# Set-up of a graph kernel on eight cores: constants waited for one by one, masked adjacency made by selects in the first Householder steps

## The chip, the cores and the metric

The kernel runs on the eight cores of one Trainium2 chip. Each core holds 8 of the 64 graphs; the matrix work on the adjacency is the same on every core. No core speaks to another. The metric is the device time in microseconds (us) of the slowest core, and the median of several runs is compared. Engines are named as in the profile: PE is TensorE, DVE VectorE, ACT ScalarE, POOL GpSimd, SP SyncE.

## The reference

The input is x (64 graphs, 128 nodes, 128 features) and one 128x128 adjacency `adj`. Four layers follow, each added to its input and normalised over the features:

```
x = layernorm(x + L0(x, adj))   # two graph convolutions relu(adj @ (x @ W + b)), then LSTMs over windows of 1 to 4 nodes
x = layernorm(x + L1(x, adj))   # L = D^-1/2 (diag(deg) - adj) D^-1/2;  U = eigh(L);  U @ MLP(U.T @ x)
x = layernorm(x + L2(x, adj))   # diag(adj) @ x W0 + triu(adj, 1) @ x W1 + tril(adj, -1) @ x W2 + bias
x = layernorm(x + L3(x, adj))   # causal attention; adj is added to the scores
```

In L1, `deg = sum(adj, 0) + sum(adj, 1) - diagonal(adj)`. L2 needs the adjacency cut into its diagonal, its upper and its lower part; L3 needs it with a very negative number above the diagonal.

## The kernel before

All of it is written out by hand: one block of instructions per engine, in the order in which the engine runs them, with semaphores (`wait_ge`, `then_inc`) between engines. There is no planner.

The work of one core goes through these stages.

1. Set-up, to 10.12 us. POOL makes the constants (L422 to L443): nine memsets, three iotas, six affine selects (an affine select keeps or replaces elements by a condition on row and column). They raise the semaphore `const_ready`, or `consts_set` where only POOL waits. SP loads adj first (L246), then everything else. DVE (L795 to L827) makes row and column sums of adj, the degrees, the normalised Laplacian `lap`, the start of the matrix pair `BQ` and the first pivot row `xrow`. PE transposes adj (L483), spreads the degree scaling over the rows (L485), transposes `lap` (L487) and spreads the first row (L490). POOL raises the degrees to the power -1/2 (L446). DVE's helper `step` counts each of its instructions on `e_vec` and waits for it before the next one.
2. Householder reduction to tridiagonal form, 126 steps (DVE L853 to L915), to 287.6 us. In step k, ACT sums the squares of the pivot row (L305; from step 63 on DVE does), POOL takes the root by a pow (L461), DVE works out the reflection (L878 to L908) and updates both matrices (L846, L850). DVE's L891 waits for the pow. Convolutions of layer L0 and transposes of weights are placed between the steps on PE and ACT.
3. Eigenvalues on DVE beside the LSTM, then the eigenvectors, then the rest of layers L1 to L3, to the end.

In the set-up POOL also cuts the transposed adjacency `adjT` into three parts, `adj3T` (L447 to L454): a product with `ident`, a product with `below`, two subtractions. A select makes `mask` from adj (L455). PE waits for all this at L674, after the eigenvectors. The order around the change is thus set by POOL's own queue and by the counts on `const_ready` (6 at L481 and L795), `e_vec` and `e_pool`.

Of the kernel before, what the change touches and what calls it, by code (L numbers as in the profile page):

```python
# [16 lines left out]
ALU = mybir.AluOpType  # L17
# [4 lines left out]
N = 128  # L22
# [10 lines left out]
NEG = -1e30  # L33
TINY = 1e-30
SPLIT = 1e-10
ZERO = 1e-8
LEAST = 1e-17
# [15 lines left out]
def build(nc, x, adj, Wg0, bg0, Wg1, bg1, Wih, Whh, bih, bhh, W1, b1, W2, b2, W3, b3, Wqkv, Wo, out):  # L53
# [3 lines left out]
    with ExitStack() as ctx:  # L57
        sbuf = lambda name, shape: ctx.enter_context(nc.sbuf_tensor(name, shape, F32))
# [4 lines left out]
        ident, ones, below, beside = (sbuf(n, [N, N]) for n in ("ident", "ones", "below", "beside"))  # L63
        iota_f, from_end = sbuf("iota_f", [N, N]), sbuf("from_end", [N, N])
        half_ident, off_diag = sbuf("half_ident", [N, N]), sbuf("off_diag", [N, N])
        iota_p = sbuf("iota_p", [N, 1])
        nhalf = sbuf("nhalf", [N, GB])

        adj_sb, adjT = sbuf("adj_sb", [N, N]), sbuf("adjT", [N, N])
        adj3T = sbuf("adj3T", [N, 3 * N])  # L70
        mask = sbuf("mask", [N, N])
# [12 lines left out]
        least_col, half_col = sbuf("least_col", [N, 1]), sbuf("half_col", [N, 1])  # L84
# [74 lines left out]
        consts_set, const_ready = sem("consts_set"), sem("const_ready")  # L159
# [261 lines left out]
        def _(pool):  # L421
            for t, val in ((ident, 0.0), (beside, 0.0), (below, 1.0), (ones, 1.0), (nhalf, -0.5), (least_col, LEAST),  # L422
                           (half_col, 0.5), (half_ident, 0.0), (off_diag, 1.0)):
                pool.memset(t[:, :], val).then_inc(consts_set, 1)
            pool.iota(iota_f[:, :], pattern=[[1, N]], base=0, channel_multiplier=0,
                      allow_small_or_imprecise_dtypes=True).then_inc(const_ready, 1)
# [4 lines left out]
            pool.wait_ge(consts_set, 9)  # L431
            pool.affine_select(out=ident[:, :], in_=ident[:, :], compare_op=ALU.not_equal, fill=1.0, base=0,
                               pattern=[[-1, N]], channel_multiplier=1).then_inc(const_ready, 1)
            pool.affine_select(out=below[:, :], in_=below[:, :], compare_op=ALU.is_gt, fill=0.0, base=0,
                               pattern=[[-1, N]], channel_multiplier=1).then_inc(const_ready, 1)
            pool.affine_select(out=beside[:, :], in_=beside[:, :], compare_op=ALU.not_equal, fill=SPLIT, base=-1,
                               pattern=[[-1, N]], channel_multiplier=1).then_inc(consts_set, 1)
            pool.wait_ge(consts_set, 10)
            pool.affine_select(out=beside[:, :], in_=beside[:, :], compare_op=ALU.not_equal, fill=SPLIT, base=1,
                               pattern=[[-1, N]], channel_multiplier=1).then_inc(const_ready, 1)  # L440
            for t, fill in ((half_ident, 0.5), (off_diag, 0.0)):
                pool.affine_select(out=t[:, :], in_=t[:, :], compare_op=ALU.not_equal, fill=fill, base=0,
                                   pattern=[[-1, N]], channel_multiplier=1).then_inc(const_ready, 1)  # L443

            pool.wait_ge(e_vec, 5)
            pool.tensor_tensor(hs[:, 4:5], hs[:, 3:4], nhalf[:, 0:1], ALU.pow).then_inc(e_pool, 1)  # L446
            pool.wait_ge(e_vec, 6)  # L447
            pool.tensor_tensor(adj3T[:, 0:N], adjT[:, :], ident[:, :], ALU.mult).then_inc(e_pool, 1)
            pool.tensor_tensor(adj3T[:, N:2 * N], adjT[:, :], below[:, :], ALU.mult).then_inc(e_pool, 1)
            pool.wait_ge(e_pool, 3)  # L450
            pool.tensor_tensor(adj3T[:, 2 * N:3 * N], adjT[:, :], adj3T[:, 0:N], ALU.subtract).then_inc(e_pool, 1)
            pool.wait_ge(e_pool, 4)
            pool.tensor_tensor(adj3T[:, 2 * N:3 * N], adj3T[:, 2 * N:3 * N], adj3T[:, N:2 * N], ALU.subtract)\
                .then_inc(e_pool, 1)  # L454
            pool.affine_select(out=mask[:, :], in_=adj_sb[:, :], compare_op=ALU.is_ge, fill=NEG, base=0,  # L455
                               pattern=[[-1, N]], channel_multiplier=1).then_inc(e_pool, 1)


            for k in range(NSTEP):
                pool.wait_ge(sumsq_done, k + 1)  # L460
                pool.tensor_tensor(norm2[:, :], sumsq4[:, :], half_col[:, :], ALU.pow).then_inc(norm_done, 1)  # L461

# [17 lines left out]
        def _(pe):  # L480
            pe.wait_ge(const_ready, 6)  # L481
            pe.wait_ge(ld_adj, 16)
            pe.transpose(bank[0][:, 0:N], adj_sb[:, :], ident[:, :]).then_inc(e_ten, 1)  # L483
            pe.wait_ge(e_vec, 9)
# [189 lines left out]
            pe.wait_ge(e_pool, 6)  # L674
# [110 lines left out]
        def _(v):  # L785
            n = [0]

            def step(ins):

                n[0] += 1  # L790
                ins.then_inc(e_vec, 1)
                v.wait_ge(e_vec, n[0])


            v.wait_ge(const_ready, 6)  # L795
            v.wait_ge(ld_adj, 16)
            step(v.tensor_reduce(hs[:, 0:1], adj_sb[:, :], AX.X, ALU.add))
            step(v.scalar_tensor_tensor(lap[:, :], adj_sb[:, :], 1.0, ident[:, :], ALU.mult, ALU.mult,
# [16 lines left out]
            step(v.tensor_tensor(lap[:, :], lap[:, :], bank[0][:, 0:N], ALU.add))  # L815
            step(v.scalar_tensor_tensor(Bm, lap[:, :], 0.5, beside[:, :], ALU.mult, ALU.add))
# [874 lines left out]
```

## Time and profile before

| | us |
|---|---|
| median of 3 runs (447.66 to 449.04) | 448.1 |
| the profiled execution | 448.78 |
| its span, slowest core (core 2) | 446.7 |
| DVE busy | 417.5 (93%) |
| PE busy | 246.0 (55%) |
| ACT busy | 163.3 (37%) |
| POOL busy | 89.5 (20%) |

The span runs from the first to the last instruction of a core. Busy time of different engines overlaps. A DVE share of 93% is a mean over stages: it is higher in the Householder steps and lower in the set-up.

### The profile page before, as it was taken

What the parts mean: (1) busy time and instruction counts of PE and PEld (TensorE: products, weight loads), DVE (VectorE), ACT (ScalarE), POOL (GpSimd) and SP (SyncE); (2) the same over time, 40 slices, a digit from 0 to 9 for tenths busy, and PEclk for the clock granted to TensorE, in tenths of its full rate; (3) what the DMA queues carried; (4) which work ended last, traced back from release to release, by engine and by line L of the source; (5) the groups of instructions that cost most, each with busy time, mean ns of one, the idle gap of its engine ahead of it and who ended that gap; (6) DMA issues with size and microseconds to landing.
All of it is one profiled execution on the core that took longest, in us unless ns stands there. A gap on an engine that the chain in (4) does not pass through costs nothing.

```text
span 446.7 us, 6580 instructions; the slowest of 8 cores (444.4 to 446.7 us)
## 1 busy us (share of the span) xinstructions
PE 246.0 (55%) x1026; PEld 194.6 (44%) x1026; DVE 417.5 (93%) x3317; ACT 163.3 (37%) x744; POOL 89.5 (20%) x169
## 2 busy tenths in 40 slices
PE   3345555555554344444232332369787675488994
PEld 1234334444442233323222222227676575477883
DVE  5999999999999999999999999999889999995986
ACT  2343343443444344333323233265435332005435
POOL 5222222222222222222322232200000000010222
PEclk9999999999999999999999999996778996599999
DMA  6500000000000000000000000000000000000001
GB/s 181 138 2 0 1 2 0 1 1 1 1 1 2 1 1 1 0 1 1 1 2 1 1 1 1 1 1 0 1 1 0 2 1 0 1 1 1 1 1 48
DMA packets 5151, 4.50 MB, mean 10 GB/s; under 512 B 466, under 2 KB 4084, under 8 KB 5108
## 3 DMA queue, kind: packets, MB, share of 16 engines
q1 hardware_dynamic: 5108, 4.08, 3.5%
q14 instruction: 35, 0.29, 0.2%
q8 instruction: 8, 0.13, 0.1%
HBM read 3.56 MB, written 0.52 MB: 9 GB/s over the span
## 4 chain that ended last, share of the span: by engine, by line
DVE 75%; PE 11%; POOL 6%; issue 4%; ACT 3%; POOLq 0%; DVEq 0%; ACTq 0%
DVE xrow L915 7%; DVE hc L891 6%; DVE junk_v L908 6%; POOL norm L461 5%; DVE hc L906 4%; DVE BQ L846 4%; PE bank L603 4%; DVE BQ L850 4%; DVE zt L874 3%; DVE hc L900 3%; ACT junk_a L305 3%; DVE terms L1126 2%; DVE dxs L881 2%; DVE upd L912 2%; DVE polys L1131 2%
## 5 line engine op out<-in xcount | busy, mean ns | idle before, releaser
L570 PE MATMUL bank<-BQ,prod 128*128 128x127 f32 (+62 forms) x252 | 86.9, 442 | 154.2 <-DVE zt L874 154.2
L570 PEld LDWEIGHTS bank<-BQ,prod 128*128 128x128 f32 x252 | 63.1, 311 | 182.6 <-DVE zt L874 181.5
L461 POOL TENSOR_TENSOR norm<-sumsq,half_col 128x1 f32<-128x1 f32 x126 | 72.6, 576 | 206.6 <-ACT junk_a L305 112.1
L307 ACT ACTIVATE junk_t<-xrow 128x126 f32<-128x126 f32 (+62 forms) x126 | 31.2, 247 | 79.0 <-DVE xrow L915 78.9
L603 PE MATMUL bank<-hid,WihT 128*128 128x128 f32 (+3 forms) x144 | 44.1, 469 | 10.8 <-DVE hid L991 9.8
L305 ACT ACTIVATE junk_a<-xrow 128x127 f32<-128x127 f32 (+62 forms) x63 | 17.8, 283 | 81.0 <-DVE xrow L915 79.9
L603 PEld LDWEIGHTS bank<-hid,WihT 128*128 128x128 f32 x144 | 32.7, 252 | 19.3 <-DVE hid L991 11.3
L341 ACT ACTIVATE gates<-bank,b_col 128x128 f32<-128x128 f32 (+3 forms) x72 | 27.2, 426 | 27.6 <-PE bank L610 21.2
L850 DVE SCALAR_TENSOR_TENSOR BQ<-xrow,upd,BQ 128x127 f32<-128x127 f32 (+62 forms) x126 | 35.3, 280 | 0.0
L915 DVE SCALAR_TENSOR_TENSOR xrow<-xrow,hc,bank 128x127 f32<-128x127 f32 (+62 forms) x126 | 35.3, 280 | 0.0
L846 DVE SCALAR_TENSOR_TENSOR BQ<-xrow,upd,BQ 128x127 f32<-128x127 f32 (+62 forms) x126 | 35.2, 279 | 0.0
L908 DVE SCALAR_TENSOR_TENSOR junk_v<-bank,hc,xrow 128x127 f32<-128x127 f32 (+62 forms) x126 | 35.0, 278 | 0.0
L891 DVE SCALAR_TENSOR_TENSOR hc<-norm,hc,sumsq 128x1 f32<-128x1 f32 x126 | 27.7, 220 | 5.7 <-POOL norm L461 1.0
L881 DVE SCALAR_TENSOR_TENSOR dxs<-BQ,xrow 128x127 f32<-128x127 f32 (+62 forms) x126 | 27.4, 218 | 0.0
L309 ACT ACTIVATE sumsq<-sumsq 128x1 f32<-128x1 f32 x126 | 24.5, 195 | 0.0
L307 ACT ACTIVATION_READ_ACCUMULATOR junk_t<-xrow 128x1 f32 x126 | 23.5, 186 | 0.0
L626 PE MATMUL bank<-ident 128*128 128x128 f32 x128 | 19.1, 302 | 7.4 <-DVE rpoly L1251 7.3
L470 POOL TENSOR_TENSOR es<-es,nhalf 128x1 f32<-128x1 f32 x1 | 0.6, 585 | 108.8 <-DVE gam L1344 108.8
L610 PE MATMUL bank<-hprev,WhhT 128*128 128x128 f32 (+2 forms) x96 | 17.8, 335 | 7.1 <-DVE hprev L991 7.1
L1126 DVE TENSOR_TENSOR terms<-wnat,polys 128x64 f32<-128x64 f32 x96 | 21.1, 220 | 0.4
L626 PEld LDWEIGHTS bank<-ident 128*128 128x128 f32 x128 | 17.9, 218 | 7.9 <-DVE rpoly L1251 7.5
L874 DVE SCALAR_TENSOR_TENSOR zt<-BQ,xrow 128x127 f32<-128x127 f32 (+47 forms) x95 | 20.9, 220 | 0.0
(411 smaller groups left out, 696.5 us busy)
## 6 DMA issues: line engine op xcount, KB each, us to landing
xs<-in_x SPq DMA_DIRECT2D x2, 256.0 KB, 3.6
out<-wnat SPq DMA_DIRECT2D x4, 128.0 KB, 2.0
W_sb<-in_L_gnn_W SPq DMA_DIRECT2D x1, 192.0 KB, 2.8
Wqkv_sb<-in_L_gnn_Wqkv SPq DMA_DIRECT2D x1, 192.0 KB, 3.1
Wg_sb<-in_L_gnn_Wg SPq DMA_DIRECT2D x2, 64.0 KB
W_sb<-in_L_gnn_W SPq DMA_DIRECT2D x2, 64.0 KB, 2.8
adj_sb<-in_adj SPq DMA_DIRECT2D x1, 64.0 KB, 1.8
Wo_sb<-in_L_gnn_Wo SPq DMA_DIRECT2D x1, 64.0 KB, 2.9
```

The source lines that it names most:

```text
L307: act.activation(junk_t[:, q + 1:N], xrow[k % 2][:, q + 1:N], ACT.Square, accum_out=tail[:, :])
L461: pool.tensor_tensor(norm2[:, :], sumsq4[:, :], half_col[:, :], ALU.pow).then_inc(norm_done, 1)
L570: pe.matmul(bank_y[k % 2][:, q:N], prod[:, z:z + 1].broadcast_to([N, N]), BQ[:, 0, q:N], start=True, stop=True)\
L603: mm = pe.matmul(out_k[k].rearrange("p (b w) -> p b w", w=nw), WihT[:, 4 * (p - 1) + gate, :], windows(p, L, s), start=True, stop=s == 0)
L626: pe.matmul(bank[spare][:, 0:N], ident[:, :], ident[:, :], start=True, stop=True)
L846: return own(v.scalar_tensor_tensor(Q[:, k + 1:N], x_q, upd[:, 1:2], Q[:, k + 1:N], ALU.mult, ALU.add))
L850: v.scalar_tensor_tensor(Bm[:, k + 1:N], x_q, upd[:, 0:1], Bm[:, k + 1:N], ALU.mult, ALU.add)\
L874: v.scalar_tensor_tensor(zt[:, q:N], Q[:, q:N], gamma if rescale else 1.0, x_q, ALU.mult, ALU.mult, accum_out=prod[:, z:z + 1]).then_inc(w ...
L881: own(v.scalar_tensor_tensor(dxs[:, q:N], Bm[:, q:N], 1.0, x_q, ALU.mult, ALU.mult, accum_out=prod[:, 0:1]))
L891: at_bv = own(v.scalar_tensor_tensor(minus_bv, norm2[:, :], half_turned, sumsq[:, :], ALU.mult, ALU.subtract))
L908: at_step = own(v.scalar_tensor_tensor(junk_v[:, q:N], y, minus_c, x_q, ALU.mult, ALU.mult, accum_out=step_y))
L915: v.scalar_tensor_tensor(nxt[:, q:N], x_q, step_y, y, ALU.mult, ALU.add).then_inc(x_ready, 1)
```

## The change

- POOL makes `ident` first and reports it alone; then the other constants, in another order. `const_ready` now counts to 11.
- The constant `below` and its memset and select are gone.
- DVE starts after the load of adj; it waits for `ident` (`const_ready` 1) after its first instruction, and for all constants (11) before L816. PE waits for 1 before the first transpose and for 2 (`ones`) before L485. POOL waits for 11 before its pow.
- The two products and two subtractions that made `adj3T` are gone. Three affine selects make its parts, one each behind the pow of steps 1, 2 and 3; the select that makes `mask` stands behind the pow of step 0. PE's wait on `e_pool` falls from 6 to 5.

```diff
@@ gpsimd: constants
-            for t, val in ((ident, 0.0), (beside, 0.0), (below, 1.0), (ones, 1.0), (nhalf, -0.5), (least_col, LEAST),
-                           (half_col, 0.5), (half_ident, 0.0), (off_diag, 1.0)):
-                pool.memset(t[:, :], val).then_inc(consts_set, 1)
-            pool.iota(iota_f[:, :], pattern=[[1, N]], base=0, channel_multiplier=0,
-                      allow_small_or_imprecise_dtypes=True).then_inc(const_ready, 1)
+            pool.memset(ident[:, :], 0.0).then_inc(consts_set, 1)
+            pool.wait_ge(consts_set, 1)
+            pool.affine_select(out=ident[:, :], in_=ident[:, :], compare_op=ALU.not_equal, fill=1.0, base=0,
+                               pattern=[[-1, N]], channel_multiplier=1).then_inc(const_ready, 1)
+            pool.memset(beside[:, :], 0.0).then_inc(consts_set, 1)
+            pool.memset(half_ident[:, :], 0.0).then_inc(consts_set, 1)
+            pool.memset(off_diag[:, :], 1.0).then_inc(consts_set, 1)
+            for t, val in ((ones, 1.0), (nhalf, -0.5), (least_col, LEAST), (half_col, 0.5)):
+                pool.memset(t[:, :], val).then_inc(const_ready, 1)
+            pool.wait_ge(consts_set, 4)
+            pool.affine_select(out=beside[:, :], in_=beside[:, :], compare_op=ALU.not_equal, fill=SPLIT, base=-1,
+                               pattern=[[-1, N]], channel_multiplier=1).then_inc(consts_set, 1)
             pool.iota(iota_p[:, :], pattern=[[0, 1]], base=0, channel_multiplier=1,
                       allow_small_or_imprecise_dtypes=True).then_inc(const_ready, 1)
             pool.iota(steps_f[:, :], pattern=[[1, PTS]], base=1, channel_multiplier=0,
                       allow_small_or_imprecise_dtypes=True).then_inc(const_ready, 1)
-            pool.wait_ge(consts_set, 9)
...
-            pool.wait_ge(consts_set, 10)
+            pool.wait_ge(consts_set, 5)
             pool.affine_select(out=beside[:, :], in_=beside[:, :], compare_op=ALU.not_equal, fill=SPLIT, base=1,
                                pattern=[[-1, N]], channel_multiplier=1).then_inc(const_ready, 1)
+            pool.iota(iota_f[:, :], pattern=[[1, N]], base=0, channel_multiplier=0,
+                      allow_small_or_imprecise_dtypes=True).then_inc(const_ready, 1)
             for t, fill in ((half_ident, 0.5), (off_diag, 0.0)):
                 pool.affine_select(out=t[:, :], in_=t[:, :], compare_op=ALU.not_equal, fill=fill, base=0,
                                    pattern=[[-1, N]], channel_multiplier=1).then_inc(const_ready, 1)
+            pool.wait_ge(const_ready, 11)
@@ gpsimd: behind the constants, and the steps
             pool.wait_ge(e_vec, 5)
             pool.tensor_tensor(hs[:, 4:5], hs[:, 3:4], nhalf[:, 0:1], ALU.pow).then_inc(e_pool, 1)
-            pool.wait_ge(e_vec, 6)
-            pool.tensor_tensor(adj3T[:, 0:N], adjT[:, :], ident[:, :], ALU.mult).then_inc(e_pool, 1)
-            pool.tensor_tensor(adj3T[:, N:2 * N], adjT[:, :], below[:, :], ALU.mult).then_inc(e_pool, 1)
-            pool.wait_ge(e_pool, 3)
-            pool.tensor_tensor(adj3T[:, 2 * N:3 * N], adjT[:, :], adj3T[:, 0:N], ALU.subtract).then_inc(e_pool, 1)
-            pool.wait_ge(e_pool, 4)
-            pool.tensor_tensor(adj3T[:, 2 * N:3 * N], adj3T[:, 2 * N:3 * N], adj3T[:, N:2 * N], ALU.subtract)\
-                .then_inc(e_pool, 1)
-            pool.affine_select(out=mask[:, :], in_=adj_sb[:, :], compare_op=ALU.is_ge, fill=NEG, base=0,
-                               pattern=[[-1, N]], channel_multiplier=1).then_inc(e_pool, 1)
+            def select(i):
+                if i == 0:
+                    pool.affine_select(out=mask[:, :], in_=adj_sb[:, :], compare_op=ALU.is_ge, fill=NEG, base=0,
+                                       pattern=[[-1, N]], channel_multiplier=1).then_inc(e_pool, 1)
+                    return
+                out = adj3T[:, (i - 1) * N:i * N]
+                kept, sign = ((ALU.is_equal, 1), (ALU.is_gt, 1), (ALU.is_gt, -1))[i - 1]
+                pool.affine_select(out=out, in_=adjT[:, :], compare_op=kept, fill=0.0, base=0,
+                                   pattern=[[-sign, N]], channel_multiplier=sign).then_inc(e_pool, 1)
             for k in range(NSTEP):
                 pool.wait_ge(sumsq_done, k + 1)
                 pool.tensor_tensor(norm2[:, :], sumsq4[:, :], half_col[:, :], ALU.pow).then_inc(norm_done, 1)
+                if k < 4:
+                    select(k)
@@ tensor
-            pe.wait_ge(const_ready, 6)
+            pe.wait_ge(const_ready, 1)
             pe.wait_ge(ld_adj, 16)
             pe.transpose(bank[0][:, 0:N], adj_sb[:, :], ident[:, :]).then_inc(e_ten, 1)
+            pe.wait_ge(const_ready, 2)
             pe.wait_ge(e_vec, 9)
...
-            pe.wait_ge(e_pool, 6)
+            pe.wait_ge(e_pool, 5)
@@ vector
-            v.wait_ge(const_ready, 6)
             v.wait_ge(ld_adj, 16)
             step(v.tensor_reduce(hs[:, 0:1], adj_sb[:, :], AX.X, ALU.add))
+            v.wait_ge(const_ready, 1)
             step(v.scalar_tensor_tensor(lap[:, :], adj_sb[:, :], 1.0, ident[:, :], ALU.mult, ALU.mult,
...
             step(v.tensor_tensor(lap[:, :], lap[:, :], bank[0][:, 0:N], ALU.add))
+            v.wait_ge(const_ready, 11)
             step(v.scalar_tensor_tensor(Bm, lap[:, :], 0.5, beside[:, :], ALU.mult, ALU.add))
```

## Rows read from the trace of the kernel before

**Rows 1.** Spans of the cores: microseconds, then mean granted TensorE clock.

```profile
core 2: 446.7 us, clock 0.952
...
core 7: 444.4 us, clock 0.953
```

**Rows 2.** Stretches of core 2: length, busy us and instructions per engine, clock, DMA.

```profile
3.47:10.12 6.65, 3.05 (x8) 1.45 (x8) 4.92 (x26) 0.27 (x2) 2.99 (x8) 1.00 0.86 229
...
20.90:287.60 266.70, 119.95 (x383) 90.02 (x383) 261.14 (x2411) 98.37 (x562) 70.13 (x122) 1.00 0.00 1
```

**Rows 3.** Waits, 0 to 10.2 us: who waited, for whom, total, times, longest.

```profile
DVE hs L797 <- POOL beside L439: 3.5, 1, 3.5
```

**Rows 4.** Load of adj: issue (start, duration), time and us to landing.

```profile
0.80 0.38 SPq L246 DMA_DIRECT2D adj_sb<-in_adj  x1
...
adj_sb<-in_adj SPq DMA_DIRECT2D x1, 64.0 KB, 1.8
```

**Rows 5.** Timeline of POOL in the set-up: start, duration, line, operation.

```profile
0.80 0.20 POOL L424 MEMSET ident<- 128x128 f32 x1 [0.29 <-POOLq L1677]
...
2.71 0.29 POOL L436 TENSOR_SCALAR_AFFINE_SELECT beside<-beside 128x128 f32<-128x128 f32 x1
3.14 0.29 POOL L439 TENSOR_SCALAR_AFFINE_SELECT beside<-beside 128x128 f32<-128x128 f32 x1
...
3.63 0.29 POOL L442 TENSOR_SCALAR_AFFINE_SELECT off_diag<-off_diag 128x128 f32<-128x128 f32 x1
...
4.94 0.56 POOL L446 TENSOR_TENSOR hs<-hs,nhalf 128x1 f32<-128x1 f32 x1 [1.02 <-DVE hs L803]
5.46 0.46 POOL L448 TENSOR_TENSOR adj3T<-adjT,ident 128x128 f32<-128x128 f32 x1
...
6.94 0.45 POOL L453 TENSOR_TENSOR adj3T<-adj3T 128x128 f32<-128x128 f32 x1
```

**Rows 6.** Timeline of DVE and PE in the set-up.

```profile
3.47 0.29 DVE L797 TENSOR_REDUCE hs<-adj_sb 128x1 f32<-128x128 f32 x1 [3.47 <-POOL beside L439]
...
3.79 0.29 DVE L798 SCALAR_TENSOR_TENSOR lap<-adj_sb,ident 128x128 f32<-128x128 f32 x1
...
5.21 0.35 DVE L805 SCALAR_TENSOR_TENSOR lap<-ident,hs,adj_sb 128x128 f32<-128x128 f32 x1
5.60 0.33 DVE L807 SCALAR_TENSOR_TENSOR hs<-hs 128x1 f32<-128x1 f32 x1
5.97 0.44 DVE L808 TENSOR_SCALAR deg_row<-ident,hs 128x128 f32<-128x128 f32 x1
...
6.46 0.79 PE L485 MATMUL bank<-deg_row,ones 128*128 128x128 f32 x2 [2.51 <-DVE deg_row L808]
7.37 0.29 DVE L811 TENSOR_TENSOR lap<-lap,bank 128x128 f32<-128x128 f32 x1 [0.43 <-PE bank L485]
...
8.61 0.29 DVE L816 SCALAR_TENSOR_TENSOR BQ<-lap,beside 128x128 f32<-128x128 f32 x1
...
9.79 0.29 DVE L827 COPY xrow<-bank 128x128 f32<-128x128 f32 x1 [0.41 <-PE bank L490]
```

**Rows 7.** Single lines: durations in ns (min/median/max), first and last start in us.

```profile
L893 DVE SCALAR_TENSOR_TENSOR inv_gam<-hc,norm x95: 150/153/160, 11.3 to 287.0; 128x1 f32<-128x1 f32 x95
...
L1492 DVE TENSOR_SCALAR UT<-UT,sg x1: 287/287/287, 408.1 to 408.1; 128x128 f32<-128x128 f32 x1
```

**Rows 8.** Householder steps 1 to 3: timeline of POOL and DVE around the pow.

```profile
12.97 0.62 POOL L461 TENSOR_TENSOR norm<-sumsq,half_col 128x1 f32<-128x1 f32 x1 [1.81 <-ACT junk_a L305]
...
14.08 0.22 DVE L891 SCALAR_TENSOR_TENSOR hc<-norm,hc,sumsq 128x1 f32<-128x1 f32 x1 [0.47 <-DVE hc L885]
...
15.86 0.61 POOL L461 TENSOR_TENSOR norm<-sumsq,half_col 128x1 f32<-128x1 f32 x1 [2.26 <-ACT junk_a L305]
...
16.54 0.22 DVE L891 SCALAR_TENSOR_TENSOR hc<-norm,hc,sumsq 128x1 f32<-128x1 f32 x1
18.34 0.68 POOL L461 TENSOR_TENSOR norm<-sumsq,half_col 128x1 f32<-128x1 f32 x1 [1.87 <-ACT junk_a L305]
```

More of the change, by code:

```diff
@@ L60, in build @@
         bank = [ctx.enter_context(nc.psum_tensor(f"bank{i}", [128, 512], F32)) for i in range(8)]
-        ident, ones, below, beside = (sbuf(n, [N, N]) for n in ("ident", "ones", "below", "beside"))
+        ident, ones, beside = (sbuf(n, [N, N]) for n in ("ident", "ones", "beside"))
         iota_f, from_end = sbuf("iota_f", [N, N]), sbuf("from_end", [N, N])
@@ L430, in _ @@
                       allow_small_or_imprecise_dtypes=True).then_inc(const_ready, 1)
-            pool.wait_ge(consts_set, 9)
[L432 to L437, printed above, removed]
-            pool.wait_ge(consts_set, 10)
+            pool.wait_ge(consts_set, 5)
             pool.affine_select(out=beside[:, :], in_=beside[:, :], compare_op=ALU.not_equal, fill=SPLIT, base=1,
                                pattern=[[-1, N]], channel_multiplier=1).then_inc(const_ready, 1)
+            pool.iota(iota_f[:, :], pattern=[[1, N]], base=0, channel_multiplier=0,
+                      allow_small_or_imprecise_dtypes=True).then_inc(const_ready, 1)
             for t, fill in ((half_ident, 0.5), (off_diag, 0.0)):
```

## The prediction

> **What bounds the kernel now.** I read the spans of the cores first [rows 1]: the profiled execution took 448.78 us, its slowest core spans 446.7 us, so 2.08 us lie outside the span; the quickest core spans 444.4 us. One kernel on eight cores thus spreads by 2.3 us in one execution, and the time is that of the slowest. The sum below is made against 448.78 us. That is 0.68 us above 448.1 us, the median of the three runs shown, and I forecast the median, so I take the gain off 448.1.
>
> The stretches come next [rows 2]. From 20.90 to 287.60 us VectorE (DVE) is busy 261.14 of 266.70 us: the Householder steps are a chain of DVE instructions, and nothing in them is shortened by the change. In the set-up, 3.47 to 10.12 us, it is busy only 4.92 of 6.65 us, and before 3.47 us it does nothing. The set-up is a serial chain as well (a row sum, a transpose, degrees, a scaling, a transpose, the first pivot row): each instruction waits for the one before, so a microsecond gained there moves everything after it. What ends the first idle time is in the view of waits [rows 3]: the first DVE instruction (L797) waited 3.5 us, to the last select of `beside` (L439), which raises `const_ready` to 6.
>
> **Part 1: the wait at the start.** L797 starts at 3.47 us. It needs only the matrix adj. Its load was issued at 0.80 us and landed 1.8 us later [rows 4]: 2.60 us. After the change L797 waits for that alone. L798 and the transpose L483 need `ident` too. Its memset stays first on GpSimd (POOL), at 0.80 us; a select that depends on the instruction before it starts 0.43 us after that one's start (L439 at 3.14 after L436 at 2.71) and takes 0.29 us [rows 5], so even with that spacing `ident` stands at 0.80 + 0.43 + 0.29 = 1.52 us, over a microsecond ahead of adj. What is late next is therefore the load. A release costs 0.03 to 0.05 us (L439 ends at 3.43, L797 starts at 3.47 [rows 5, 6]), so L797 starts at about 2.65 us: a gain of 3.47 - 2.65 = 0.82 us. The load is the first in SyncE's queue, and the change moves no DMA and nothing past a DMA; POOL issues none. Bounds: the landing is rounded, and a release may cost nothing or 0.1 us, which makes the term 0.70 to 0.90.
>
> The waits added are met long before. POOL has in its new order 8 memsets, 5 selects and 3 iotas between 0.80 us and the pow, where it had 9, 6 and 3 that ended at 3.63 + 0.29 = 3.92 us [rows 5]. Hence they end no later than about 3.9 us even with two more gaps of some 0.15 us, and L446, the pow, cannot start before DVE has made its input: 4.94 - 0.82 = 4.12 us. Behind POOL's new wait for `const_ready` 11 stands that pow, and L807 waits for it; margin 0.2 us or more. DVE's new wait for 11 stands before L816, at 8.61 - 0.82 us or a little before: met. TensorE's (PE's) wait for `ones` stands before L485: met. Where DVE waits for two things in the trace (L807, 5.60, after L805 ended at 5.56 [rows 6]) the gap is 0.04 us, as after one; I count the added waits at nothing, at most 0.03 us each on the chain.
>
> **Part 2: POOL's products leave the set-up.** Now POOL runs L448 from 5.46 to L453 at 6.94, four two-input products of 0.45 us, the first and the last of which stand in [rows 5], right beside the DVE chain. DVE instructions under them are long [rows 6, 7]. L807 (128x1, scalar constant) took 0.33 us; the same form alone, L893 in the steps, takes 0.153. L808 (128x128, scalar from a tile) took 0.44 us; L1492, the same form with POOL idle, takes 0.287. Both lie on the chain, since PE's L485 starts at 6.46 when L808 is done. So 0.18 + 0.15 = 0.33 us go. L809, the next one, may shrink too, but it lies beside L485, and DVE waits 0.43 us for L485 before L811 (7.37) as it is. Worth nothing. L807 has a second input, the pow: it ends at 4.94 + 0.56 = 5.50 us, before L805 (5.56), and both move together, so the gain of L807 is not lost there. Bounds of the term: 0 (if the length has another cause) and 0.36.
>
> **Part 3: the selects in the steps.** Four of them, 0.29 us each (mask, then three of adj), follow the pow of steps 0 to 3. POOL is not in its own way: after the pow of step 2 (starts 15.86, 0.61 long) it stands idle for 1.87 us until that of step 3 (18.34), and a select fills 0.29 of it [rows 8]. Nobody waits for the results before PE's wait on `e_pool` after the eigenvectors, some 400 us on. What remains is DVE work beside them: L891 starts at 16.54, 0.07 us after the pow's end at 16.47, so L891 and the three small instructions behind it lie beside the select, and all are on the chain. The nearest rows for a select beside DVE are in the set-up: L798 (two SBUF inputs) starts at 3.79 while the select of `off_diag` runs from 3.63 to 3.92, and took 0.29 us; L816, the same form with POOL idle, took 0.29 [rows 5, 6]. I take that: 0. The upper bound is a DVE that stands for each whole select, 4 x 0.29 = 1.16 us; between them lies what L807 lost under a two-input product, 0.18 us each, 0.72 in all. None of them can bring a gain, because those steps lose no POOL work.
>
> On this point the rows say that a select delays no DVE instruction and a product does. The Trainium skill (SBUF — State Buffer, "Who interferes with whom") states that DVE with two SBUF inputs contends with a GpSimd instruction that reads SBUF, and that the one which comes first holds the port for its whole length. Its sum would be about 4 x 0.25 us back, and a forecast of almost no change. L807 fits that rule, L798 under the select does not.
>
> **Sum.** 0.82 + 0.33 - 0 = 1.15 us: PE's L485 starts at 5.31 instead of 6.46, L827 (9.79) at 8.64, the span becomes 445.55, the execution 447.63, and the median 448.1 - 1.15 = 446.95, call it 447.0 us (-0.26%).
>
> **Rivals.**
> A. The selects stop DVE. L891 follows the pow as the select does; if each holds it 0.25 us, 1.0 us goes back: 448.1 - 0.15 = 447.95. For it: the long L807 and L808. Against it: L798.
> B. In step 1 DVE stands still from 13.61 to 14.08 us before L891, though the pow it waits for ended at 12.97 + 0.62 = 13.59 us [rows 8]; in step 2 L891 follows the pow's end by 0.07 us. No row gives its cause. If it hangs on what stood ahead in the instruction streams, or on the crowded loads of that stretch, it can vanish: 1.15 + 0.47 = 1.62, 446.5 us. That it stays is likelier, as the order in the steps is kept.
> C. The same stall ends at a fixed moment (14.08 us) rather than after a fixed count: the whole gain up to there is swallowed, 448.1 us. Nothing in the rows ties it to a moment, and nothing excludes it.
> D. Slower: each select delays the chain by more than 0.29 us. At its place, behind the pow of steps 0 to 3, that takes POOL holding DVE as long as one of its two-input products runs, 0.45 us: 4 x 0.45 = 1.80, less 1.15, is +0.65: 448.75 us. It decides above 1.15 / 4 = 0.29 us for each select; to be slower by 0.3% it must be over 0.62. Nothing shows a DVE instruction lengthened by more than 0.2 us.
> That the change does not do what it says (DVE still released late) would need adj to land later than read here, which [rows 4] speaks against.
>
> **Chances.** Forecast 0.64, A 0.15, B 0.12, C 0.05, D 0.04. About 0.3% (1.34 us) is what a measurement of this kernel can tell from no change; the three runs alone spread by 1.38 us. The forecast lies 0.19 us inside that bound, so with some 0.6 us of scatter between two medians it still reads as faster in about 4 of 10; B does in 2 of 3, the others hardly. Together 0.64 x 0.38 + 0.12 x 0.67 + 0.02 gives 0.34; a little more, since the bounds of part 2 and of the slowest core leave room below: 0.38 faster, 0.04 slower, 0.58 within. The range goes from B with its scatter, 445.8, to A and C with theirs, 448.3.
>
> **What would show it.** Right: L797 released by the load at 2.6 to 2.7 us; L807 near 0.15 us and L808 near 0.29; L485 at 5.3; L827 at 8.6; L891 in steps 0 to 3 unchanged at 0.22 us, 0.60 to 0.68 us after the pow's start; step 4 begun 1.15 us earlier. Wrong: L807 or L808 still long (part 2 falls), L891 to L906 of steps 0 to 3 stretched or late (A or D), the gap before L891 in step 1 gone or grown (B, C), or a step stretch of other length after 20 us.

## The result, and the profile after

The changed kernel took 447.11 us, median of 22 runs (445.86 to 449.65), beside 448.69 us of the kernel before in 22 runs on the same chips (447.45 to 449.04). Ratio 0.9967, 95% interval 0.9959 to 0.9976: faster by 0.33%, some 1.5 us. That it is faster is clear; whether it is more or less than 0.3% is not, as the interval reaches from 0.24 to 0.41%. The forecast was 447.0 us and 1.15 us less. In a later session the same kernel came to 0.9964 (0.9952 to 0.9977).

The span and the busy share of DVE and POOL, from the page of the changed kernel:

```profile
span 445.3 us, 6580 instructions; the slowest of 8 cores (443.4 to 445.3 us)
...
PE 245.8 (55%) x1026; PEld 194.6 (44%) x1026; DVE 416.1 (93%) x3317; ACT 163.2 (37%) x744; POOL 88.5 (20%) x166
```

DVE lost 1.4 us of busy time, POOL 1.0 us, and the slowest core's span 1.4 us (446.7 in [rows 1]). The longest wait of the set-up (view of waits, 0 to 9.5 us; who, for whom, total, times, longest) has another releaser now:

```profile
DVE hs L800 <- DMA adj_sb<-in_adj: 2.7, 1, 2.7
```

The timeline of the set-up, core 2 (start, duration, engine, line, operation, and in brackets the idle time before it with what ended it). L800 is L797 of before, L811 is L807, L812 is L808, L489 is L485, L832 is L827; compare with [rows 5, 6]:

```profile
1.22 0.29 POOL L424 TENSOR_SCALAR_AFFINE_SELECT ident<-ident 128x128 f32<-128x128 f32 x1 [0.23 <-POOL ident L422]
...
2.69 0.29 DVE L800 TENSOR_REDUCE hs<-adj_sb 128x1 f32<-128x128 f32 x1 [2.69 <-DMA adj_sb<-in_adj]
...
3.01 0.29 DVE L802 SCALAR_TENSOR_TENSOR lap<-adj_sb,ident 128x128 f32<-128x128 f32 x1
3.05 0.41 POOL L444 TENSOR_SCALAR_AFFINE_SELECT half_ident<-half_ident 128x128 f32<-128x128 f32 x1
3.23 0.08 DVE L802 DVE_READ_ACCUMULATOR lap<-adj_sb,ident 128x1 f32 x1
3.36 0.29 DVE L805 TENSOR_REDUCE hs<-bank 128x1 f32<-128x128 f32 x1
...
3.94 0.15 DVE L807 TENSOR_SCALAR hs<-hs 128x1 f32<-128x1 f32 x1
...
4.25 0.56 POOL L449 TENSOR_TENSOR hs<-hs,nhalf 128x1 f32<-128x1 f32 x1 [0.55 <-DVE hs L807]
...
4.93 0.16 DVE L811 SCALAR_TENSOR_TENSOR hs<-hs 128x1 f32<-128x1 f32 x1
5.12 0.29 DVE L812 TENSOR_SCALAR deg_row<-ident,hs 128x128 f32<-128x128 f32 x1
...
5.55 0.77 PE L489 MATMUL bank<-deg_row,ones 128*128 128x128 f32 x2 [2.30 <-DVE deg_row L812]
...
8.86 0.29 DVE L832 COPY xrow<-bank 128x128 f32<-128x128 f32 x1 [0.41 <-PE bank L494]
```

`ident` stands at 1.51 us and the load of adj ends the wait at 2.69. The two instructions behind the pow are 0.16 and 0.29 us long where they were 0.33 and 0.44. The first pivot row starts 0.93 us earlier than before, not 1.15.

Steps 1 and 2 in the same view:

```profile
12.05 0.61 POOL L462 TENSOR_TENSOR norm<-sumsq,half_col 128x1 f32<-128x1 f32 x1 [1.57 <-ACT junk_a L305]
...
12.54 0.15 DVE L890 SCALAR_TENSOR_TENSOR hc<-tail,hc 128x1 f32<-128x1 f32 x1
12.63 0.29 POOL L457 TENSOR_SCALAR_AFFINE_SELECT adj3T<-adjT 128x128 f32<-128x128 f32 x1
12.74 0.22 DVE L896 SCALAR_TENSOR_TENSOR hc<-norm,hc,sumsq 128x1 f32<-128x1 f32 x1
...
15.12 0.29 POOL L457 TENSOR_SCALAR_AFFINE_SELECT adj3T<-adjT 128x128 f32<-128x128 f32 x1
15.21 0.22 DVE L896 SCALAR_TENSOR_TENSOR hc<-norm,hc,sumsq 128x1 f32<-128x1 f32 x1
```

L896 (L891 before) starts 0.11 and 0.09 us after the select, ends 0.04 and 0.02 us after it, and keeps its 0.22 us (0.23 in step 0, where it starts 0.07 us after the select). And the standstill of 0.47 us ahead of it in step 1 [rows 8] is gone: it starts 0.05 us after L890 ends.

The whole kernel scatters by a microsecond and more, so the experiments are read from the trace. For each run I took five spans on every core and give the median of the eight: the start of the first DVE instruction; from there to the start of the first pivot row; step 1 and steps 4 to 125, each from one update of the pivot row to another; and the start of the last update, from the start of the span (us).

| run | first DVE | to first pivot row | step 1 | steps 4 to 125 | last update |
|---|---|---|---|---|---|
| before | 3.47 | 6.33 | 2.88 | 267.71 | 287.73 |
| changed | 2.68 | 6.17 | 2.49 | 267.65 | 286.35 |
| changed_again | 2.72 | 6.19 | 2.49 | 267.83 | 286.56 |
| order_only | 2.67 | 6.53 | 2.49 | 267.81 | 286.88 |
| selects_only | 3.47 | 6.02 | 2.88 | 267.80 | 287.52 |
| selects_in_setup | 2.67 | 6.16 | 2.49 | 267.80 | 286.49 |
| one_memset_more | 3.47 | 6.33 | 2.49 | 267.85 | 287.50 |
| one_memset_less | 2.70 | 6.16 | 2.89 | 267.51 | 286.66 |
| select_every_step | 2.67 | 6.16 | 2.49 | 268.68 | 287.34 |
| product_every_step | 2.65 | 6.16 | 2.48 | 286.76 | 305.40 |
| late_wait_first | 2.62 | 5.95 | 2.48 | 267.54 | 285.95 |
| seven_pairs | 2.71 | 6.05 | 2.49 | 267.80 | 286.44 |
| seven_pairs_padded | 2.66 | 6.02 | 2.49 | 267.95 | 286.55 |

The rows changed and changed_again, the same program, show the scatter: 0.18 us in steps 4 to 125, some 0.02 in the set-up. By them the change brings 1.17 to 1.38 us up to the last update: 0.75 to 0.79 at the start, 0.14 to 0.16 in the set-up, 0.39 in step 1, the rest in the later steps, where it is inside the scatter. The whole kernel gained some 1.5 us; the 0.2 to 0.4 us between the two come behind the last update or are scatter, and no run tells which.

### The profile page after: what moved, and what is told of

Same layout as the page of the kernel before. It is cut to its first block, busy times and chain, and to the rows that moved or that the text cites. A ratio compares the mean times of both kernels' runs of the same rounds, so it can differ in the third digit from the quotient of the medians.

```text
span 445.3 us, 6580 instructions; the slowest of 8 cores (443.4 to 445.3 us)
## 1 busy us (share of the span) xinstructions
PE 245.8 (55%) x1026; PEld 194.6 (44%) x1026; DVE 416.1 (93%) x3317; ACT 163.2 (37%) x744; POOL 88.5 (20%) x166
## 4 chain that ended last, share of the span: by engine, by line
DVE 76%; PE 9%; POOL 6%; issue 5%; ACT 3%; DMA 0%; POOLq 0%; DVEq 0%; ACTq 0%
DVE xrow L920 7%; DVE hc L896 6%; DVE junk_v L913 6%; POOL norm L462 5%; DVE hc L911 4%; DVE BQ L851 4%; DVE BQ L855 4%; DVE hc L905 3%; DVE zt L879 3%; ACT junk_a L305 3%; DVE terms L1131 3%; DVE dxs L886 2%; PE bank L607 2%; DVE polys L1136 2%; DVE upd L917 2%
## 5 line engine op out<-in xcount | busy, mean ns | idle before, releaser
L896 DVE SCALAR_TENSOR_TENSOR hc<-norm,hc,sumsq 128x1 f32<-128x1 f32 x126 | 27.6, 219 | 5.7 <-POOL norm L462 1.2
L905 DVE RECIPROCAL hc<-hc 128x1 f32<-128x1 f32 x126 | 20.7, 164 | 0.3
```

The source lines that it names most:

```text
L896: at_bv = own(v.scalar_tensor_tensor(minus_bv, norm2[:, :], half_turned, sumsq[:, :], ALU.mult, ALU.subtract))
```

## The experiments

My theory after the result had four terms: DVE is released by the load (0.79 us); the products' neighbours get short (0.33 us); the added waits cost something (the set-up gained 0.16 us behind the first instruction, not 0.33); and the standstill of step 1 went, by a cause unknown.

**The two halves alone.** order_only is the changed kernel with `below`, the four products and the select put back behind the pow:

```diff
             pool.tensor_tensor(hs[:, 4:5], hs[:, 3:4], nhalf[:, 0:1], ALU.pow).then_inc(e_pool, 1)
+            pool.wait_ge(e_vec, 6)
+            pool.tensor_tensor(adj3T[:, 0:N], adjT[:, :], ident[:, :], ALU.mult).then_inc(e_pool, 1)
...
-                if k < 4:
-                    select(k)
```

> The changed kernel, but the four products and the select that follow the pow are back in the set-up (with the constant below, one memset and one select more), and nothing stands in the steps. If the terms add up as the traces suggest, the first DVE instruction starts at 2.65 to 2.75 us, the two DVE instructions behind the pow are 0.33 and 0.44 us long again, and the first pivot row starts at 9.79 - 0.78 + 0.16 = 9.17 us, so the gain of the set-up is 0.60 us. Rival (the products cost nothing, the length of the two instructions has another cause): they stay at 0.16 and 0.29 us and the first pivot row starts at 8.86. The standstill of 0.47 us in step 1: it is gone if it hangs on the place of DVE's instructions in the code, which has one wait more here as in the changed kernel; it is there if it hangs on what POOL does in the steps.

selects_only is the kernel before with the opposite edit: products out, `select(k)` into steps 0 to 3, the constants and waits as they were.

> The kernel before with the products and the select taken from the set-up and four selects in steps 0 to 3; constants and waits as before. DVE still starts at 3.47 us; the two instructions behind the pow are 0.15 and 0.29 us long, and the first pivot row starts at 9.79 - 0.33 = 9.46 us. Rival (selects stop DVE): the steps 0 to 3 are each 0.1 to 0.29 us longer than in the kernel before. The standstill of step 1: there if it hangs on the place of DVE's instructions (their number is that of the kernel before), gone if POOL's work in the steps or the load traffic at that moment decides.

Timeline of order_only, core 2:

```profile
5.01 0.33 DVE L813 SCALAR_TENSOR_TENSOR hs<-hs 128x1 f32<-128x1 f32 x1
5.28 0.45 POOL L455 TENSOR_TENSOR adj3T<-adjT,below 128x128 f32<-128x128 f32 x1
5.37 0.44 DVE L814 TENSOR_SCALAR deg_row<-ident,hs 128x128 f32<-128x128 f32 x1
...
9.26 0.29 DVE L834 COPY xrow<-bank 128x128 f32<-128x128 f32 x1 [0.41 <-PE bank L496]
```

and of selects_only:

```profile
5.61 0.16 DVE L809 SCALAR_TENSOR_TENSOR hs<-hs 128x1 f32<-128x1 f32 x1
5.81 0.29 DVE L810 TENSOR_SCALAR deg_row<-ident,hs 128x128 f32<-128x128 f32 x1
...
9.48 0.29 DVE L829 COPY xrow<-bank 128x128 f32<-128x128 f32 x1 [0.41 <-PE bank L492]
...
13.78 0.22 DVE L893 SCALAR_TENSOR_TENSOR hc<-norm,hc,sumsq 128x1 f32<-128x1 f32 x1 [0.46 <-DVE hc L887]
```

With the products the two instructions are long, without them short, whichever kernel they stand in: the term is real, 6.33 - 6.02 = 0.31 us in the one pair of kernels and 6.53 - 6.17 = 0.36 us in the other. order_only's first pivot row came at 9.26 us, not 9.17: behind the first DVE instruction it is 6.53 - 6.33 = 0.20 us slower than the kernel before, and the only things added there are waits (and POOL work at another moment). Between selects_only and the changed kernel, the same difference without the products, it is 0.15. So the waits cost 0.15 to 0.20 us. The standstill stayed with selects_only and went with order_only: POOL's selects are not its cure. The ratios, 0.9972 (0.9933 to 1.0011) and 1.0002 (0.9964 to 1.0040), tell neither from no change.

**The selects in the set-up.** selects_in_setup moves the four selects to where the products had been:

```diff
+            pool.wait_ge(e_vec, 6)
+            for i in range(4):
+                select(i)
-                if k < 4:
-                    select(k)
```

> The changed kernel with the same four selects right behind the pow of the set-up, none in the steps. If it is the two-input product that lengthens DVE's instructions and a select that does not, the two instructions behind the pow stay at 0.16 and 0.29 us and the first pivot row starts within 0.05 us of the changed kernel's, given the same landing of adj. Rival (any POOL work on large tiles that reads SBUF holds the port for its whole length): they are 0.3 us or more, and the first pivot row comes 0.2 to 0.5 us later.

```profile
4.94 0.29 POOL L452 TENSOR_SCALAR_AFFINE_SELECT mask<-adj_sb 128x128 f32<-128x128 f32 x1
5.09 0.16 DVE L813 SCALAR_TENSOR_TENSOR hs<-hs 128x1 f32<-128x1 f32 x1
5.19 0.85 POOL L457 TENSOR_SCALAR_AFFINE_SELECT adj3T<-adjT 128x128 f32<-128x128 f32 x3
5.29 0.29 DVE L814 TENSOR_SCALAR deg_row<-ident,hs 128x128 f32<-128x128 f32 x1
```

Four selects beside the same DVE instructions, and both are as short as with POOL idle (6.16 us to the first pivot row, as the changed kernel's 6.17). What helped was 0.29 us of select in place of 0.45 us of product; the move into the steps brought nothing more. That a select holds no DVE instruction doesn't follow: L813 starts when 0.14 us of the `mask` select are left and takes 0.16 us by itself, so a hold to the select's end could not be seen here. The next runs show it.

**The price of one select, and of one product, in the steps.** One more behind the pow of each of 122 steps:

```diff
                 if k < 4:
                     select(k)
+                else:
+                    pool.wait_ge(spare_done, k - 4)
+                    pool.affine_select(out=spare_p[:, :], in_=adj_sb[:, :], compare_op=ALU.is_gt, fill=0.0, base=0,
+                                       pattern=[[-1, N]], channel_multiplier=1).then_inc(spare_done, 1)
```

> The changed kernel with one more select of adj into a spare tile behind the pow of each of steps 4 to 125, so that 126 steps carry a select where the changed kernel has 4. If a select costs the chain nothing, the stretch from step 4 to the end of the last step stays at 267.7 us (267.5 to 267.9 on the cores of the changed kernel). Rival (each holds DVE for what the port rule gives, 0.1 to 0.29 us): 122 x 0.1 to 0.29 = 12 to 35 us longer. An effect of 0.01 us for each select would show as 1.2 us.

and with `pool.tensor_tensor(spare_p[:, :], adj_sb[:, :], ident[:, :], ALU.mult)` in its place:

> The same with a two-input product of 128x128 behind the pow of steps 4 to 125 in place of the select. In the set-up of the kernel before, such products made a small DVE instruction 0.17 us longer. If it is the second SBUF input of POOL's instruction that does it, the steps get longer here and not with the select: 122 x 0.17 = 21 us, between 12 and 50 us as one, two or three DVE instructions fall under it. Rival (the length in the set-up had another cause): the stretch stays at 267.7 us.

The line behind the pow, first with selects, then with products (durations in ns, min/median/max; first and last start):

```profile
L902 DVE SCALAR_TENSOR_TENSOR hc<-norm,hc,sumsq x126: 205/229/232, 10.4 to 286.8; 128x1 f32<-128x1 f32 x126
```

```profile
L901 DVE SCALAR_TENSOR_TENSOR hc<-norm,hc,sumsq x126: 207/400/409, 10.3 to 304.6; 128x1 f32<-128x1 f32 x126
```

With POOL idle the line takes 0.219 us (its median in the kernel before). A select makes it 0.229, a product 0.400. The stretch of steps 4 to 125 grew by 268.68 - 267.74 (the mean of the two runs of the changed kernel) = 0.94 us, or 0.008 us for each select, and by 19.0 us, or 0.156 us, for each product. Of the small instructions of the step only this one is regularly longer; the next, L903, keeps its 0.15 us. The forecast of nothing for the four selects holds to 0.03 us, and the price of 0.1 us or more for each falls. The product's price lies between the bounds I had set; the 0.18 us by which the line grows is what L807 lost in [rows 6].

But it is not so that a product holds DVE and a select does not. In both runs the line ends with POOL's instruction. On the eight cores together L901 ran 962 times with more than 0.26 us of the product still to come, took anything from 0.290 to 0.409 us, and each time ended 0.011 to 0.022 us after the product did. L902 ran 632 times with 0.215 us or more of the select to come, took 0.223 to 0.232 us, and ended 0.005 to 0.013 us after the select. With less than 0.206 us to come both kept to 0.204 to 0.222 us. So the instruction lasts its own 0.219 us, or to 0.01 us behind POOL's end if that is later. The select, 0.29 us long and begun some 0.07 us before L902, leaves just 0.22 us. One row where the order in time is closer tells it plainly. L896, the 0.15 us instruction on `tail`, usually starts before the select; here, on core 7, it starts 0.02 us after it and takes 0.28 us (of the 16 times that it starts behind the select, always by less than 0.02 us, it took 0.28 or 0.29 us in four and 0.15 in the others):

```profile
157.19 0.29 POOL L469 TENSOR_SCALAR_AFFINE_SELECT spare_p<-adj_sb 128x128 f32<-128x128 f32 x1
157.21 0.28 DVE L896 SCALAR_TENSOR_TENSOR hc<-tail,hc 128x1 f32<-128x1 f32 x1
```

Beside a product the same instruction (L895, core 7) takes 0.45 us; a RECIPROCAL, which reads one input, is not held (core 3):

```profile
166.21 0.45 POOL L469 TENSOR_TENSOR spare_p<-adj_sb,ident 128x128 f32<-128x128 f32 x1
166.23 0.45 DVE L895 SCALAR_TENSOR_TENSOR hc<-tail,hc 128x1 f32<-128x1 f32 x1
...
175.73 0.47 POOL L469 TENSOR_TENSOR spare_p<-adj_sb,ident 128x128 f32<-128x128 f32 x1
...
175.80 0.15 DVE L898 RECIPROCAL gam_rep<-inv_gam 128x2 f32<-128x2 f32 x1
```

Both kinds of POOL work hold DVE; they differ in how much of them is left when DVE's instruction comes.

**The standstill.** Two edits that change only how many instructions DVE has ahead of step 1. one_memset_more, in the kernel before:

```diff
             v.memset(inv_gam[:, 0:1], 1.0)
+            v.memset(junk_v[:, 0:1], 0.0)
```

> The kernel before with one more memset of one column on DVE among those that stand before the first pivot row, where DVE waits for PE anyway. Nothing on the chain changes: the first pivot row stays at 9.79 us. If the standstill in step 1 hangs on the place of DVE's instructions in the code, it moves or is gone and the steps come 0.39 to 0.47 us earlier; if it hangs on time or on the other engines it stays at 0.47 us.

one_memset_less, in the changed kernel, moves `v.memset(E_rep[:, N - 1:N], 0.0)` behind the last step.

> The changed kernel with one of DVE's memsets of one column moved from before the first pivot row to behind the last step. DVE then has as many instructions ahead of step 1 as the kernel before had. If the standstill of step 1 hangs on the place of DVE's instructions in the code, it is back: step 1 takes 2.88 us instead of 2.49. If it hung on anything else that the change altered, step 1 stays at 2.49 us.

Step 1 of one_memset_more (core 1):

```profile
13.50 0.15 DVE L886 SCALAR_TENSOR_TENSOR hc<-tail,hc 128x1 f32<-128x1 f32 x1
13.70 0.22 DVE L892 SCALAR_TENSOR_TENSOR hc<-norm,hc,sumsq 128x1 f32<-128x1 f32 x1
```

and of one_memset_less (core 3):

```profile
12.67 0.15 DVE L889 SCALAR_TENSOR_TENSOR hc<-tail,hc 128x1 f32<-128x1 f32 x1
13.30 0.22 DVE L895 SCALAR_TENSOR_TENSOR hc<-norm,hc,sumsq 128x1 f32<-128x1 f32 x1 [0.48 <-DVE hc L889]
```

Both went as the place in the code would have it: one instruction more cures the kernel before (2.49 us), one less brings the standstill back into the changed one (2.89 us), on all eight cores. The change has one separate wait instruction more on DVE (3519 records against 3518, with 3317 of them doing work in both), and that is what took 0.39 us off step 1. It is not free. The kernel before (first row) stands still again at step 27, the changed one (the other two) at steps 60 (the expectation of changed_again says 64 by a miscount) and 66:

```profile
77.69 0.22 DVE L906 SCALAR_TENSOR_TENSOR hc<-BQ,hc,prod 128x2 f32<-128x2 f32 x1 [0.28 <-issue]
```

```profile
150.38 0.22 DVE L896 SCALAR_TENSOR_TENSOR hc<-norm,hc,sumsq 128x1 f32<-128x1 f32 x1 [0.39 <-POOL norm L462]
...
164.12 0.16 DVE L898 SCALAR_TENSOR_TENSOR inv_gam<-hc,norm 128x1 f32<-128x1 f32 x1 [0.17 <-DVE hc L896]
```

Counted among DVE's records from the start (from 0, separate waits included), the late instruction is number 59 and 571 in the kernels of the one kind (before, selects_only, one_memset_less) and number 1211, with 1339 behind it, in those with one instruction more (product_every_step has 1211 alone). These numbers lie whole multiples of 128 apart. That holds for the smaller delays too: in all thirteen traces, from step 1 to the end of the steps, each instruction that on all eight cores has 0.11 us or more of idle time beyond that of the same line in the steps around it is number 59 plus a multiple of 128; there is no exception. The places stay where they are in the count, and an added instruction changes which line falls on them; most lines lose nothing there.

In steps 4 to 125 the kind with one instruction more is 0.14 to 0.3 us slower (one_memset_more against before; the two runs of the changed kernel against one_memset_less), about as much as the scatter between two runs of one program. So the 0.39 us in step 1 is sure, and a part of it is given back: at the last update one_memset_more is 287.73 - 287.50 = 0.23 us ahead of the kernel before.

**The waits.** late_wait_first exchanges five pairs of waits of the changed kernel, meant so that the one met last is named first:

```diff
-            pool.wait_ge(const_ready, 11)
             pool.wait_ge(e_vec, 5)
+            pool.wait_ge(const_ready, 11)
...
-            pe.wait_ge(const_ready, 2)
             pe.wait_ge(e_vec, 9)
+            pe.wait_ge(const_ready, 2)
...
-            def step(ins):
+            def step(ins, first=None):
                 ins.then_inc(e_vec, 1)
+                if first:
+                    v.wait_ge(*first)          # (e_pool, 1), (e_ten, 2), (e_ten, 3)
                 v.wait_ge(e_vec, n[0])
```

> The changed kernel with five pairs of waits written in the other order, so that the wait met last is named first: on POOL before the pow of the set-up, on PE before the spreading of the degrees, on DVE before the three instructions that wait for the pow and for PE. In the traces the wait named second becomes an instruction of its own, and when that one is met last its release costs 0.10 to 0.15 us instead of 0.03 to 0.05. Expected: pow 0.07 us, PE 0.08 us, two of the DVE waits 0.06 us each earlier, so the first pivot row comes 0.2 to 0.3 us earlier for the same landing of adj (6.16 us after the first DVE instruction now, 5.9 then). Rival (the gap is the semaphores' way between engines): nothing changes. The time of the kernel moves by 0.06%, which the rounds can hardly tell; the trace decides.

```profile
3.94 0.15 DVE L808 TENSOR_SCALAR hs<-hs 128x1 f32<-128x1 f32 x1
4.18 0.56 POOL L448 TENSOR_TENSOR hs<-hs,nhalf 128x1 f32<-128x1 f32 x1 [0.48 <-DVE hs L808]
...
5.12 0.29 DVE L812 TENSOR_SCALAR deg_row<-ident,hs 128x128 f32<-128x128 f32 x1
5.46 0.80 PE L488 MATMUL bank<-deg_row,ones 128*128 128x128 f32 x2 [2.21 <-DVE deg_row L812]
```

DVE's instructions start at the same 3.94 and 5.12 us as in the changed kernel's timeline, so the rows compare directly. The pow starts at 4.18 instead of 4.25, PE at 5.46 instead of 5.55. In the median the first pivot row comes 0.22 us sooner. The medians of the eight cores say where. The pow starts 0.08 us after its input instead of 0.15, but DVE's next instruction, L811, gains nothing by it: DVE's own wait, now named second, is the later of the two there, and the gap is 0.11 us in both kernels. PE starts 0.09 us sooner behind `deg_row` (0.15 us before, 0.05 or 0.06 now). DVE's two waits for PE, ahead of L814 and L817, give the rest; at the second, 0.04 us after PE's end instead of 0.11. These two pairs stood in the kernel before as well, so of the 0.22 us only PE's 0.09 belongs to a wait that the change added.

The price of the added waits, which the forecast had at nothing, is read between the kernel before and the changed one: the pow 0.15 instead of 0.08 us after its input, so that it ends no longer ahead of DVE's L809 (L805 of before), and L811 (L807 of before) starts 0.11 instead of 0.04 us behind the later of the two; and PE 0.15 instead of 0.05 us after `deg_row`. That is 0.07 + 0.09 = 0.16 us on the chain, within the 0.15 to 0.20. The trace of the changed kernel has the wait that is named second as an instruction of its own,

```profile
L448 POOLq EVENT_SEMAPHORE  x1: 17/17/17, 4.1 to 4.1; - x1
```

and it is this one that the last arrival ended.

seven_pairs exchanges two more (PE's wait for adj with that for `ident`; DVE's for the first transpose with that for its own instruction).

> The changed kernel with the order of two waits exchanged in seven places of the set-up: the five of the run before, PE's wait for the load of adj ahead of the first transpose, and DVE's wait for that transpose. Five pairs brought the first pivot row from 6.16 to 5.96 us after the first DVE instruction; with seven 5.85 to 5.93 is expected, as the transpose's release is 0.04 us sooner. Rival (the row sum on DVE and not the transpose ends last there): it stays at 5.96. In the time of the kernel 0.2 to 0.3 us, under 0.1%. The standstills are where those of the changed kernel are, as DVE's instructions keep their number.

It missed: 6.05 us, 0.10 worse than with five. L805, which waits for L802's sum and for the transpose, is the place: in the changed kernel it starts at 3.36 us, 0.05 us after the accumulator of L802 was read; in seven_pairs the gap is 0.12 us:

```profile
3.21 0.08 DVE L803 DVE_READ_ACCUMULATOR lap<-adj_sb,ident 128x1 f32 x1
3.41 0.29 DVE L805 TENSOR_REDUCE hs<-bank 128x1 f32<-128x128 f32 x1
```

There DVE's own wait is met last and must be named first; I had taken it for the transpose. The miss confirms the rule from the other side, as L811 of late_wait_first does.

seven_pairs_padded adds one memset to it, as above.

> The same with one more memset of one column on DVE before the first pivot row, where DVE waits for PE. DVE's instructions now stand two places later than in the kernel before, one later than in the changed kernel. If standstills come where an instruction falls on a certain place of the code, that of 0.39 us at 150 us moves or is gone and others may come: either all steps without a standstill (0.39 us gained) or one or two elsewhere. Rival (only the one place ahead of step 1 mattered, and that at 150 us has its own cause): it stays at 150 us.

The standstill at 150 us is gone, and the one at record 1339 = 1211 + 128 has grown from 0.17 to 0.32 us:

```profile
163.85 0.22 DVE L894 SCALAR_TENSOR_TENSOR hc<-norm,hc,sumsq 128x1 f32<-128x1 f32 x1 [0.32 <-DVE gam_rep L891]
```

Two more stand at records 315 and 1723 (0.17 and 0.18 us), again 59 plus multiples of 128; at both the changed kernel loses 0.13 to 0.15 us. So what falls on these places moves with the code, and the standstills did not vanish for any of the three counts tried.

The traces have one thing more at these places: the packets of 8 KiB in the queue that the profile calls "instruction". On core 2 of the kernel before, each of the 21 places 59, 187, 315 and so on to 2619 has such a packet, which starts between 0.6 us before and 0.8 us after the instruction at that place. At seven other distances within the 128 that I tried, 0 or 1 of 21 has one. Around the standstill of step 27 (view of DMA, 77.5 to 79 us) it is the only packet:

```profile
q14 instruction: 1, 0.01, 2.0%
```

changed_again is the changed kernel unedited, in the rounds of these two.

> The changed kernel itself, on the same chip and in the same rounds as the two below, for their comparison. By the traces so far: the first pivot row 6.16 us after the first DVE instruction, step 1 in 2.49 us, one standstill of 0.39 us at 150 us (step 64) and none before step 64.

**A version better than both?** late_wait_first is the fastest of the table up to the last update (285.95 us), 0.4 us ahead of the changed kernel. In whole times it isn't told apart: 447.77 us (ratio to before 0.9989, 0.9954 to 1.0025), seven_pairs 447.26 (0.9969), seven_pairs_padded 447.40 (0.9965), changed_again 447.23 (0.9964). late_wait_first also ran in other rounds, on another chip, than the other three. Its gain in the set-up is shown, one in the time of the kernel is not.

## Why the prediction was right, and where it was not

- *Direction, size and range:* 447.11 us measured against 447.0 forecast. The measured gain, some 1.5 us, is 0.3 to 0.4 more than forecast. I had held "within 0.3%" likelier than faster; the interval of 0.24 to 0.41% leaves that open.
- *Part 1, start by the load:* right in kind; 0.79 us in the median against 0.82. The load ended the wait at 2.57 to 2.82 us on the eight cores.
- *Part 1, added waits at nothing, at most 0.03 us each:* wrong. They cost 0.15 to 0.20 us together, by the pow's wait (0.07) and PE's (0.09). I had read a gap of 0.04 us at L807 of before, where the second wait was met no later than the first. I should have looked at a wait that another engine ends: L811, 0.12 us after PE's end at 7.25 [rows 6].
- *Part 2, products out of the set-up:* right, 0.31 and 0.36 us against 0.33, by two experiments of opposite sign.
- *Part 3, selects cost nothing:* the size was right, 0.008 us each; the reason, that "a select delays no DVE instruction and a product does", was not. A select holds a two-input DVE instruction to its end as a product does (0.28 us instead of 0.15 in the row of core 7). L798 under the select of `off_diag` could not show it: it starts at 3.79 with 0.13 us of the select left and takes 0.29 us by itself. That a select behind the pow costs next to nothing is a coincidence of lengths, 0.22 us left of it when an instruction of 0.219 us starts. There was luck in this term.
- *Rival A, selects stop DVE:* its mechanism is real, its price of 0.25 us each is not. What is lost is only what POOL still has to run beyond DVE's own length: 0.01 us behind a select, 0.18 behind a product. The Trainium skill's rule (SBUF — State Buffer, "Who interferes with whom"), that DVE with two SBUF inputs and a GpSimd instruction reading SBUF exclude each other, is borne out by both: the DVE instruction ends 0.005 to 0.013 us after the select and 0.011 to 0.022 us after the product. It also goes the other way: the select L444, started 0.04 us after DVE's two-input L802, took 0.41 us instead of 0.29.
- *Rival B, the standstill goes:* it came true beside the forecast, not instead of it; I gave it 0.12 and took its staying as likelier "as the order in the steps is kept". That step failed: what counts is not the order but how many instructions stand ahead, and the added wait is one. The 0.47 us were not won whole either: 0.39 in step 1, some 0.2 by the last update.
- *Rivals C and D:* not seen.

So the forecast was near partly by luck: two mistakes had opposite signs, 0.15 to 0.20 us too much from the waits and 0.39 us too little from step 1, of which some 0.2 last to the end of the steps; and a third, on the selects, came to 0.03 us.

## What to carry to other kernels

Ask which constant or load each first instruction really needs, and wait for that alone. Where an instruction has two waits, find in the trace which is met last and name it first: 0.06 to 0.09 us at each such place on a serial chain; then look again, as an exchange can make the other one late. Beside a chain of small DVE instructions with two inputs, ask how much of POOL's instruction is left when DVE's starts, and keep that under DVE's own length: a short select did, a product did not. A rule isn't refuted by a row in which it could not have shown. When a microsecond is at stake look for standstills that move when an instruction is added before them; a gain or loss of 0.4 us can be that and not the edit.

## What was not expected of the hardware

- DVE stands still for 0.13 to 0.48 us at some of the places in its instruction stream that lie 128 records apart: records 59 and 571 with one count of instructions ahead, 1211 and 1339 with one more, 315, 1339 and 1723 with two more, on every core. The Trainium skill (Runtime: NRT & Kernel Launch, "Instruction fetch mechanics") says that engines fetch their code in blocks while they run and that crossing a block costs little, mostly hidden. The trace agrees that such places come at even distances and that most cost nothing; here they are 128 records apart with a packet of 8 KiB at each. No run changed the fetching itself, so that it is the cause is likely and not shown.
- Of two waits on one instruction, the one named second becomes an instruction of its own; ended last, it costs 0.06 to 0.09 us more than the one named first.
- In the steps a small DVE instruction with two inputs that starts after a 128x128 select or product of POOL does not end before it: 0.219 us become 0.229 behind a 128x128 select of 0.29 us and 0.400 behind a 128x128 product of 0.45 us, and 0.15 become 0.28 and 0.45 in the few cases where it starts 0.02 us behind them. A one-input RECIPROCAL is not held (0.15 us).
